# State arithmetic on GpSimd, weight scaling and low parts on VectorE, and another TensorE order in the prelude

**Profiler page.** How to read it: one execution, slowest core, us unless ns; L and a number is a source line. 1 busy time by engine, 2 the same in 40 slices (tenths; PEclk the granted TensorE clock), 3 DMA queues, 4 the chain that set the end, 5 groups by cost and what they waited for, 6 DMA issues and landing times.

```text
span 114.9 us, 1994 instructions; the slowest of 8 cores (113.4 to 114.9 us)
## 1 busy us (share of the span) xinstructions
PE 104.2 (91%) x642; PEld 90.0 (78%) x642; DVE 81.7 (71%) x296; ACT 68.1 (59%) x177; POOL 41.7 (36%) x88
## 2 busy tenths in 40 slices
PE   6999999999769996990999998999898999999890
PEld 6999788887547884970989887976775999999790
DVE  0298975897999679998645856964486697779261
ACT  4103336799934547773359898425557887788700
POOL 6424187300048055180254386413226403430400
PEclk9999999999999999999589999999999999999999
DMA  1999999999100000000000000000000000000112
GB/s 55 155 350 321 301 266 323 314 331 347 41 0 3 0 6 3 3 0 0 0 0 0 0 6 0 0 0 0 0 0 6 0 0 3 0 0 6 46 43 94
DMA packets 3998, 8.68 MB, mean 76 GB/s; under 512 B 586, under 2 KB 1108, under 8 KB 3732
## 3 DMA queue, kind: packets, MB, share of 16 engines
q1 hardware_dynamic: 3988, 8.56, 24.3%
HBM read 8.03 MB, written 0.52 MB: 74 GB/s over the span
## 4 chain that ended last, share of the span: by engine, by line
PE 56%; DVE 18%; ACT 9%; POOL 6%; issue 4%; DMA 3%; POOLq 0%; SPq 0%; DVEq 0%
PE BB L575 5%; PE T L550 5%; PE A L364 5%; PE BB L579 4%; POOL rstd L936 4%; DMA vec<-vectors 3%; PE T L352 3%; PE A L367 3%; POOL rstd L942 3%; PE BB L563 2%; PE BB L636 2%; PE XA L364 2%; PE A L470 2%; DVE small L1140 2%; PE XB L364 2%
## 5 line engine op out<-in xcount | busy, mean ns | idle before, releaser
L942 POOL TENSOR_TENSOR rstd<-ss,mhalf 128x1 f32<-128x1 f32 x24 | 14.0, 597 | 28.9 <-ACT SQ L808 28.8
L936 POOL TENSOR_TENSOR rstd<-ve,mhalf 128x1 f32<-128x1 f32 x16 | 8.7, 558 | 20.6 <-ACT NRM L735 15.3
L831 ACT ACTIVATE G<-T,vec,gam 128x256 f32<-128x256 f32 x24 | 12.2, 560 | 4.9 <-PE T L550 4.9
L364 PE MATMUL A<-W,HH 128*128 128x256 f32 x40 | 7.3, 303 | 3.0 <-DVE HH L1333 3.0
L550 PE MATMUL T<-ident,NRM 128*128 128x128 f32 x48 | 9.2, 292 | 0.7 <-ACT NRM L816 0.4
L1027 DVE CAST GH<-G 128x256 fp32r<-128x256 f32 x20 | 5.9, 294 | 4.1 <-ACT G L831 3.8
L808 ACT ACTIVATE SQ<-A,root_eps 128x256 f32<-128x256 f32 x12 | 5.7, 475 | 5.0 <-PE A L367 3.4
L1058 DVE TENSOR_SCALAR NRM<-X,nmean,rstd 128x256 f32<-128x256 f32 x12 | 5.8, 489 | 4.0 <-POOL rstd L936 3.5
L659 PE MATMUL T<-SQ 128*128 128x128 f32 x40 | 7.6, 380 | 1.0 <-DVE SQ L1345 1.0
L735 ACT ACTIVATE NRM<-X,sbias 128x256 f32<-128x256 f32 x12 | 6.0, 504 | 4.0 <-DVE sbias L1040 3.9
L659 PEld LDWEIGHTS T<-SQ 128*128 128x128 f32 x40 | 7.4, 292 | 1.0 <-DVE SQ L1345 1.0
(11 more groups left out here) (261 smaller groups left out, 293.9 us busy)
## 6 DMA issues: line engine op xcount, KB each, us to landing
QI<-q SPq DMA_DIRECT2D x6, 256.0 KB, 14.2
WF<-scales SPq DMA_DIRECT2D x6, 256.0 KB, 14.4
BN<-lru_b SPq DMA_DIRECT2D x1, 1024.0 KB, 11.3
CT<-lru_c SPq DMA_DIRECT2D x1, 1024.0 KB, 13.6
X<-x SPq DMA_DIRECT2D x2, 256.0 KB, 5.3
WFOLD<-w_fold SPq DMA_DIRECT2D x1, 512.0 KB, 6.0
WGATE<-w_gates SPq DMA_DIRECT2D x1, 512.0 KB, 7.0
WP<-w_p SPq DMA_DIRECT2D x2, 256.0 KB, 7.8
```

What stands on the lines that cost most here:

```text
L364: pe.matmul(out, hi[:, k, i * P:(i + 1) * P], W[:, slot, wp, k, :], start=False, stop=False)
L831: act.activation(G[j][:, c], T[:, c, 0:PT], ACT.Gelu, scale=gam[:, b, c:c + 1], bias=col(V_BET + b, c)).then_inc(g_done, 1)
L936: pool.tensor_tensor(rstd[:, t:t + 1], ve[:, t:t + 1], mhalf[:], ALU.pow).then_inc(ln_rstd, 1)
L942: pool.tensor_tensor(rstd[:, t:t + 1], ss[:, t:t + 1], mhalf[:], ALU.pow).then_inc(ff_rstd, 1)
```

**Timings so far.**

- time, median of 3 runs: 117.3 us (116.85 to 117.41)
- profiled execution: 116.73 us, span 114.9 us
- spans of the cores: 113.4 to 114.9 us
- TensorE (PE) busy: 104.2 us, 91%
- VectorE (DVE) busy: 81.7 us, 71%
- ScalarE (ACT) busy: 68.1 us, 59%
- GpSimd (POOL) busy: 41.7 us, 36%
- chain that ended last: PE 56%, DVE 18%, ACT 9%, POOL 6%

**Task.**

```python
x = x + rglru_branch(layernorm(x))     # two projections, folded conv, gates, scan over 512 steps, Wp3
x = x + ffn(layernorm(x))              # 3 blocks of 2 quantised LoRA linears, LayerNorm + GELU between
x = x + lru(layernorm(x))              # diagonal complex state update, below
x = x + ffn(layernorm(x))              # the same six weights again

# lru: Lambda = exp(-exp(nu_log)) * exp(i * exp(theta_log)); x_re, x_im is one state for all tokens
lam_re, lam_im = lam_mod * cos(theta), lam_mod * sin(theta)
xn_re = lam_re * x_re - lam_im * x_im + gammas * Bu_re
xn_im = lam_re * x_im + lam_im * x_re + gammas * Bu_im
y = 2.0 * (xn_re @ C_re.T - xn_im @ C_im.T) + u @ D.T

# ffn weight: w = (q / 7.5 - 1) * repeat(scale, 16) ; effective weight w + lora_b @ lora_a
```

**Change tried.** GpSimd takes the small arithmetic of the state and gives up the scaling of weights 4 and 5 and all low parts of weights, which go to VectorE; ScalarE no longer prepares weights 4 and 5. Both halves of the state sum (`C_re` and `C_im`, eight terms) are made on VectorE, and one product with ones spreads it. In the first feed-forward layers VectorE's work is ordered anew. On TensorE, `project2(0)` comes ahead of the second pair's transposition, `fold_lru(0, 1)` ahead of `project3(0)`, the last two LoRA products ahead of `project3(1)`, and the transpositions of `ffa`'s `between` one step earlier in one layer.

```diff
# TensorE
@@ ffa
+                if (use, b, j) == (0, 0, 1):
+                    between()
                 for i in range(TPP):
                     ffa_row(use, b, j, i)
                 if (use, b) == (0, 0):
-                    if between:
-                        between()
@@
-            def state_row(some):
-                for n in some:
...
-                    ins = pe.matmul(B[1][0:2 * LOW_ROW, 0:D], st_im[:, n] if n < SC else ones[:], CT[:, 1, n] if n < SC else st_out[:],
-                                    start=(n == 0), stop=(n == SC))
...
+            def state_row():
+
+                pe.wait_ge(x_done, NT + TPP)
+                pe.wait_ge(state_sum, 1)
+                pe.wait_ge(id_zero, 3)
+                pe.matmul(B[1][0:2 * LOW_ROW, 0:D], ones[:], st_out[:], start=True, stop=True).then_inc(lrow_mm, 1)
@@
             turn_norm(LN1, 0)
             fold_conv_bias()
+            project2(0)
             turn_norm(LN1, 1)
-            project2(0)
             project2(1)
@@
             fold_lru(0, 0)
+            fold_lru(0, 1)
             project3(0)
+            lora(range(NLO, NLIN))
             project3(1)
-            lora(range(NLO, NLIN))
-            fold_lru(0, 1)
             turn_norm(LN2, 0)
             fold_lru(1, 0)
@@
             feed_forward(0)
-            state_row(range(SC - 1))
+            state_row()
             turn_norm(LN3, 0)
-            state_row(range(SC - 1, SC + 1))
# ScalarE
-            for i in BY_POOL:
-                dequant(i)
@@
-                            ff_norms(use, b, j)
+                            ff_norms(use, b, j, (0,))
                             weight_high(2)
+                            ff_norms(use, b, j, (1,))
# GpSimd
-            def weight_low(i):
...
+            def lru_state():
+
+                ang, z2 = small[:, M_TH], small[:, M_ANG2]
+                cos, sin, mod = small[:, M_COS], small[:, M_SIN], small[:, M_LMOD]
+                t1, t2 = small[:, M_T1], small[:, M_T2]
+                chained(pool.tensor_tensor(z2, ang, ang, ALU.mult))
+                chained(pool.tensor_scalar(sin, z2, SIN_POLY[0], SIN_POLY[1], ALU.mult, ALU.add))
+                chained(pool.tensor_scalar(cos, z2, COS_POLY[0], COS_POLY[1], ALU.mult, ALU.add))
+                both = small[:, M_COS:M_SIN + 1]
+                twice = bass.AP(z2.tensor, z2.offset, [*z2.ap[:1], [0, 2], *z2.ap[1:]])
+                for cs, cc in zip(SIN_POLY[2:], COS_POLY[2:]):
+                    chained(pool.tensor_tensor(both, both, twice, ALU.mult))
+                    pool.tensor_scalar(sin, sin, cs, None, ALU.add).then_inc(pchain, 1)
+                    pool_links[0] += 1
+                    chained(pool.tensor_scalar(cos, cos, cc, None, ALU.add))
...
+                for k, (a, b, op, factor) in enumerate(((Z_XRE, Z_XIM, ALU.subtract, 2.0), (Z_XIM, Z_XRE, ALU.add, -2.0))):
+                    chained(pool.tensor_tensor(t1, cos, states(a), ALU.mult))
+                    chained(pool.tensor_tensor(t2, sin, states(b), ALU.mult))
+                    chained(pool.tensor_tensor(t1, t1, t2, op))
+                    last = pool.tensor_scalar(st[:, k], t1, factor, None, ALU.mult)
...
             reduce_angles()
-            scale_weight(4)
-            ln_rstds(LN2, 0)
-            scale_weight(5)
-            ln_rstds(LN2, 1)
+            lru_state()
+            for j in range(NPAIR):
+                ln_rstds(LN2, j)
# VectorE
-            def lru_state():
...
             def state_rows():
...
+                parts = [(h, k) for h in range(2) for k in range(SC)]
+                for h, k in parts[1:-1]:
+                    yield from lstt(st_out[:], CT[:, h, k], st[:, h, k:k + 1], st_out[:], ALU.mult, ALU.add)
@@
+            def weight_low(i):
+                dve.wait_ge(wf_hi, parts_of_weight(i))
+                low(W[:, i, 1], WF[i][:], W[:, i, 0], wf_lo)
@@
-            ln_norms(LN1, 1)
             dve.wait_ge(bconv_mm, 1)
             dve.tensor_tensor(bconv[:], B[1][:, 0:KC], vec[:, V_CONVB * KC:(V_CONVB + 1) * KC], ALU.add).then_inc(bconv_done, 1)
+            ln_norms(LN1, 1)
@@
+            add_to_x(a_tiles, (p3_mm, 0), 0, 0, (0,))
             for c in range(KC):
-                add_to_x(a_tiles, (p3_mm, 0), 0, 0, (c,))
                 product(1, c)
+            add_to_x(a_tiles, (p3_mm, 0), 0, 0, (1,))
@@
             whole_weight(0)
+            whole_weight(1)
+            scale_weight(3)
             ln_norms(LN2, 1)
-            whole_weight(1)
             whole_weight(2)
-            scale_weight(3)
             whole_weight(3)
             lru_weight()
@@
             def weights_beside(b, j):
-                if b == 0:
-                    whole_weight(4 + j)
+                for i in ((2,), (3,), (4,), (5,), (0,), (1,))[NPAIR * b + j]:
+                    weight_low(i)
                 if (b, j) == (0, 0):
-                    beside(lru_chain, NS)
-                if (b, j) == (0, 1):
-                    beside(state_chain, 2)
+                    scale_weight(4)
+                    whole_weight(4)
+                    scale_weight(5)
+                    beside(state_chain, 4)
+                elif (b, j) == (0, 1):
+                    whole_weight(5)
+                    beside(state_chain, NS)
```

More of the change, by code:

```diff
@@ L80 @@
 NUPDATE = 4
-NEARLY = 2
 COPIED = (3, 2, 4, 5)
-BY_POOL = (4, 5)
 CHAIN = (5, 0, 6, 0, 0, 0)
@@ L182, in build_program @@
         root_eps = sb("root_eps", [P, 1])
[L183 to L186, removed]
+        st = sb("st", [P, 2, SC])
         st_out = sb("st_out", [P, D])
@@ L214, in build_program @@
         logs_done, lmod, bfac_ready = sem("logs_exp"), sem("lambda_modulus"), sem("b_factors")
-        b_scaled, lru_fold, state_done, lrow_mm = sem("b_scaled"), sem("lru_folded"), sem("state_imaginary"), sem("lru_row_mm")
-        q_done, deq_done, minus1_set = sem("q_scaled"), sem("weight_dequantised"), sem("minus_one")
-        state_sum, angles_done, pchain = sem("state_summed"), sem("angles"), sem("pool_chain")
+        b_scaled, lru_fold, state_done, lrow_mm = sem("b_scaled"), sem("lru_folded"), sem("state"), sem("lru_row_mm")
+        state_sum, pchain = sem("state_summed"), sem("pool_chain")
         lru_done = sem("lru_weight_whole")
@@ L624, in fold_lru @@
                     ins.then_inc(lru_fold, 1)
-            def state_row(some):
-                for n in some:
[L630 to L635, removed]
-                    ins = pe.matmul(B[1][0:2 * LOW_ROW, 0:D], st_im[:, n] if n < SC else ones[:], CT[:, 1, n] if n < SC else st_out[:],
-                                    start=(n == 0), stop=(n == SC))
-                    if n == SC:
-                        ins.then_inc(lrow_mm, 1)
+            def state_row():
[3 more added lines that the diff above has]
+                pe.matmul(B[1][0:2 * LOW_ROW, 0:D], ones[:], st_out[:], start=True, stop=True).then_inc(lrow_mm, 1)
             def lru(j):
@@ L721, in _ @@
             act.activation(sp[:, 0], vec[:, V_LAM * KC:(V_LAM + 1) * KC], ACT.Abs).then_inc(lam_abs, 1)
-            act.wait_ge(minus1_set, 1)
             act.wait_ge(lam_abs, 1)
@@ L792, in weight_high @@
                 high(W_FF0 + i, WF[i][:], wf_hi)
[L794 to L800, removed]
             def ff_squares(use, b, j):
@@ L907, in _ @@
             pool.memset(mhalf[:], -0.5).then_inc(id_zero, 1)
-            pool.memset(minus1[:], -1.0).then_inc(minus1_set, 1)
             pool.wait_ge(id_zero, 2)
@@ L927, in _ @@
             pool.tensor_tensor(sel[:], picked(0), picked(LOW_ROW), ALU.add).then_inc(sel_ready, 1)
-            def low(out, src, hi, done):
-                pool.tensor_tensor(out, src, hi.bitcast(F32), ALU.subtract).then_inc(done, 1)
             def ln_rstds(r, j):
@@ L942, in ff_rstds @@
                     pool.tensor_tensor(rstd[:, t:t + 1], ss[:, t:t + 1], mhalf[:], ALU.pow).then_inc(ff_rstd, 1)
-            def weight_low(i):
-                pool.wait_ge(wf_hi, parts_of_weight(i))
-                low(W[:, W_FF0 + i, 1], WF[i][:], W[:, W_FF0 + i, 0], wf_lo)
             pool_links = [0]
@@ L980, in reduce_angles @@
                 drop_turns(small[:, M_TH], small[:, M_Q1])
[L981 to L989, removed]
+                chained(pool.tensor_scalar(small[:, M_TH], small[:, M_TH], 2 * PI, None, ALU.mult))
+            def lru_state():
[12 more added lines that the diff above has]
+                    chained(pool.tensor_scalar(cos, cos, cc, None, ALU.add))
+                chained(pool.tensor_tensor(sin, sin, ang, ALU.mult))
+                pool.wait_ge(lmod, 1)
+                twice = bass.AP(mod.tensor, mod.offset, [*mod.ap[:1], [0, 2], *mod.ap[1:]])
+                chained(pool.tensor_tensor(both, both, twice, ALU.mult))
+                for k, (a, b, op, factor) in enumerate(((Z_XRE, Z_XIM, ALU.subtract, 2.0), (Z_XIM, Z_XRE, ALU.add, -2.0))):
[3 more added lines that the diff above has]
```

(28 more changed lines are left out.)

**Forecast.** TensorE (91% busy) was taken as the bound, except where VectorE is late in the first feed-forward layers. 3.1 + 1.5 + 0.8 + 1.0 - 0.6 = 5.8 us, cut to 5.3, gave 112.0 us, range 110.2 to 114.8.

**After the run.** Run time went down by 5.2%.

The changed kernel takes 111.13 us (median of 4 runs, 110.91 to 111.20), against 117.2 us for the kernel before (median of 4 runs). The ratio is 0.948, 95% interval 0.945 to 0.951: 6.1 us, or 5.2%, faster. The profiled execution took 110.91 us with a span of 108.9 us; the cores lie between 108.1 and 108.9 us. Ratios of this and all later runs are to executions of the kernel before made beside them, and leave out executions in which one die ran slower at a lower clock.

A forecast was written before the change was run, and what follows sets the result against it.

The forecast's parts named there:

- The waits of TensorE: First feed-forward layers: 5.8 us leaves VectorE, some 3.5 us joins it; 3.1 of TensorE's 4.0 us of waits come back.
- The prelude: Before the output projection: moved fold and LoRA products fill TensorE's idle pieces, VectorE's normalisation is no longer held; 1.5 us back.
- The state row: Dropping three broadcast state products (1.44 us in the chain) and the fourth saves perhaps 0.8 us; the third normalisation is late too.
- The clock: After the 3.0 us gap the granted clock averages 0.68 for 5.4 us; a shorter gap may return 1.0 us.
- Low parts on VectorE: The remaining low parts of weights, put on VectorE, cost perhaps 0.6 us.
- GpSimd's chain: 34 new small GpSimd operations from about 21.1 us, some 0.28 us each, end near 31 us, before the statistics of about 34.7.
- stalls between VectorE and GpSimd: Reason for cutting the summed gain from 5.8 to 5.3 us.

**Why the prediction was right, and where its steps missed.**

The main cause of the gain is that the state arithmetic, 5.8 us of small chained instructions, left VectorE's list, where a split that TensorE needed stood behind it. With this one move made in the kernel before, it took 111.69 instead of 117.2 us, and with it undone in the changed kernel 118.19 instead of 111.13 us. Of the 5.8 us, 4.8 are the arithmetic's own, and 1.0 is a hold-up of one of its instructions by a low part on GpSimd. The prediction, 112.0 us with a range of 110.2 to 114.8, named this cause; the measured 111.13 us lies inside. Term by term, by cores that held full clock unless said:

- **The waits of TensorE, forecast 3.1 us back.** Measured 3.2: the 1.0 us wait for the state-update weight went, the 3.0 us wait for the split became 0.8. The forecast that 3.5 us of wide work would take the arithmetic's place held as well (3.6 us), with 0.6 instead of 0.7 us for a weight-wide instruction and 0.45 instead of 0.35 us for a state sum. The remaining 0.8 us is that work's: with the state sums one layer later the kernel took 110.41 us.
- **The prelude, forecast 1.5 us.** Here the step failed in its reason, and that its size came near is luck. About 1.2 us came; this is the remainder of the 4.4 us by which TensorE was ahead at the second unsplit product, less the 3.2 us of waits. The forecast gave it to moved TensorE work that fills idle pieces of 0.7 and 0.9 us, and counted nothing for the earlier first projection. With the old order back the kernel took 111.46 us, no resolved difference: the idle pieces gave 1.0 us, but the earlier first projection brought two new waits, 0.8 us together. Most of the gain came from GpSimd: its weight-wide scaling had run beside a VectorE product, which took 1.46 us instead of 0.42, and with that scaling alone made later the kernel before took 116.29 us, 1.0 us less (0.7 us of it seen on TensorE). The prediction had seen such a hold-up at the normalisation, but not at this product.
- **The state row, forecast 0.8 us.** Measured 1.1, one product instead of five: from the end of the first feed-forward use to the powers of the fourth normalisation it took 10.0 us with five products, also with the arithmetic alone moved, and 8.9 us with one.
- **The clock, forecast 1.0 us.** Mis-sized: it gave back about 1.4 us. From the wait's end to the end of the use, a core whose clock fell took 21.35 us and one that held it 19.91 us, both in the profile of the kernel before.
- **Low parts on VectorE, forecast a cost of 0.6 us.** Measured 0.9 in the first feed-forward use. It is the same hold-up with the engines changed about: a pair of GpSimd powers beside a low part takes 1.47 instead of 1.07 us. Back on GpSimd the low parts cost more, 112.57 us, since there they hold VectorE up ahead of the split.
- **GpSimd's chain, forecast to end near 31 us.** Wrong by 4 us. Its small operations were to start 0.28 us apart; many lasted 0.4 to 0.6 us instead of 0.2 while VectorE worked, and the last ended just before the powers that stood behind it, as GpSimd's timeline after shows. This cost nothing here, because VectorE first had an update to make that waited for TensorE: it came to the normalisation at 36.27 us, 0.4 us after the first power was ready, and TensorE came to it at 36.8 us.

```profile
35.13 0.22 POOL L972 TENSOR_SCALAR st<-small 128x4 f32<-128x4 f32 x1
35.32 1.09 POOL L906 TENSOR_TENSOR rstd<-ve,mhalf 128x1 f32<-128x1 f32 x2
```

The measured terms are 3.2 + 1.2 + 1.1 + 1.4 - 0.9 = 6.0 us, by which the spans of the slowest cores differ (114.9 and 108.9 us); the 1.2 is a remainder and no measurement of its own. The uncut sum of the prediction, 5.8 us, was nearer to it than the 5.3 us to which it was cut "for stalls between VectorE and GpSimd". The change removed more of these stalls from the path than it made: some 1 us at the product and 1.0 us within the arithmetic, against 0.9 us in the layers.

What single moves won does not add up to the whole: moving the arithmetic alone won 5.5 us and the whole change 6.1, since the rest of the change adds wide work where the move had made room. Most of that rest is a trade: its 1.1 us from the state row and its shorter prelude stand against a new 0.8 us wait and 0.9 us in the layers.

**What to carry to other kernels.**

Before costing an engine's total, look at what stands in its list ahead of the one output that another engine waits for: 5.8 us of tiny instructions at the wrong place cost 3.0 us of wait and 1.4 us of clock, on an engine that was 71% busy. Move such a chain to where nobody waits, and then count what fills the place again. When a GpSimd operation over a whole weight is moved, look at which VectorE instruction it ran beside; its price stands in that instruction's longer duration: 1.46 us instead of 0.42 for one product.

**What the runs showed of the hardware.**

A wide GpSimd product and a VectorE instruction with two SBUF inputs hardly shared time. Beside one, a VectorE product took 1.46 instead of 0.42 us, a weight scaling 1.24 instead of 0.68 us, and an instruction on 128x4 elements 1.21 instead of 0.16 us. Of the VectorE instructions with one tensor input, a pair of normalisations was held too: 1.87 us beside a GpSimd scaling, 0.73 us in the kernel after. In the run with the low parts on GpSimd, the product from 42.37 to 43.65 us was met by a scaling that started at 42.96 and ended at 44.20 us, which is about its own 0.6 us after the product's end. Where the VectorE instruction started first, GpSimd paid: in the kernel after, low parts on VectorE started at 56.01 and 60.48 us, and the pairs of GpSimd powers from 56.14 and 60.62 us took 1.47 us each instead of 1.07. The Trainium skill, in "SBUF — State Buffer", section "Who interferes with whom", says that a VectorE instruction with two SBUF inputs contends with a GpSimd instruction that reads SBUF, that the lock on the shared ports is exclusive, and that the order of issue decides who blocks; these traces agree, with the 0.6 us on one side and the 0.4 us on the other.

TensorE's clock fell with waits of one length on some cores and not on others. With the 3.0 us wait it fell on six of eight cores, with 5.6 us on all eight, with 1.6 us on two, and with 0.8 us on none, each in one profile. In each of the first three the slowest core, the one that sets the kernel's time, was one that had lost clock, so such a wait costs more than its length: 1.4 us on top of 3.0, and 2.1 us on top of 5.6.
